# Cross-attention and feed-forward on one core: the second pair's scores directly behind the first pair's on TensorE

## The chip, the cores and the metric

The kernel runs on one core of a Trainium2 chip. The metric is the device time of one execution in microseconds (us). The kernel before takes 650.57 us, the median of three runs (650.09 to 650.79).

## The reference

One layer of cross-attention, then a small feed-forward layer with a router, both with a residual. Cut to what matters:

```python
# x (8, 128, 512), ctx (8, 128, 512); Wq (512, 4096), Wk, Wv (512, 512), Wo (4096, 512)
h = layernorm(x)
kv = concat([ctx, h], axis=1)                        # 256 keys
q = (h @ Wq).reshape(8, 128, 4, 8, 128)              # 4 key heads x 8 query heads each
k, v = (kv @ Wk), (kv @ Wv)                          # (8, 256, 4, 128)
attn = softmax(einsum('bqhgd,bkhd->bhgqk', q, k) / sqrt(128))
x = x + einsum('bhgqk,bkhd->bqhgd', attn, v).reshape(8, 128, 4096) @ Wo
xf = layernorm(x)
routing = softmax(xf @ gate_w.T)                     # 8 routes
x = x + (xf * (routing @ in_scale)) @ sign(weight).T * (routing @ out_scale) + bias
```

All of it is in single precision. The kernel splits each operand of a product into a high and a low part and sums three products of them (high by high, low by high, high by low).

## The kernel before

Each engine runs its own program, and the order in each is written out by hand; semaphores tie them together. After a first part (projections of keys and values, which are parked in memory, and the first queries) come **64 steps**: 4 groups (one for each key head) of 2 quads (4 query heads each) of 8 steps (one for each batch element t). Quads are numbered q = 0 to 7.

A step (g, qd, t) of TensorE, `step` at L1936, runs five blocks in this order:

- `attend` (L1793): probabilities times values of step t, 6 matmuls of 512 columns into av_bank.
- `scores(ahead, 0)` (L1771): the scores of heads 0 and 1 of the quad for the step that lies LEAD = 3 steps ahead, 6 matmuls of 256 columns into bank 0.
- `q_product` (L1735): a part of the **next quad's queries**, 12 matmuls of 512 columns in steps 0 to 5, 6 in steps 6 and 7. They are made by seven products (numbered u = 0 to 6) that VectorE adds up afterwards.
- `scores(ahead, 1)`: the same for heads 2 and 3 into bank 1.
- `project_out` (L1829): the output projection of step t, 12 matmuls of 512 columns.

The last quad has no next one; its steps run `final_step`, where the two pairs of scores stand behind each other in most steps.

`scores` waits for what it reads and overwrites. Its waits (L1773 to L1785), shortened:

```python
elif t % HALF == 0:                                   # HALF = 4, UNITS = 8
    if q > 0 and t == HALF:
        pe.wait_ge(proj_lo, queries(q, (UNITS, UNITS - 2)[p]))
    else:
        pe.wait_ge(proj_lo, queries(q, QH * (t // HALF) + 2 * p + 2))
...
pe.wait_ge(exp_ready[p], steps(g, qd, t))
```

proj_lo counts the units of a quad's queries that are finished. There are eight units, in the order of `c_units` (L277): number 0 to 3 are the four heads for batch elements 0 to 3, number 4 to 7 those for elements 4 to 7. ScalarE makes a unit's high part (`c_half`, L940), VectorE the low part (`c_rest`, L1298), and the end of the latter raises proj_lo. For t = 0, `scores(.., 0)` waits for two units, `scores(.., 1)` for four. In bank p, exp_ready[p] tells that the exponentials of the step before have been read.

VectorE's program for a step (L1486) begins like this, with `ahead` again three steps on:

```python
if t == 5 and not final:
    c_rest(q + 1, 2)
o_scale(g, qd, t)          # waits for attend
row_max(*ahead, 0)         # waits for scores(ahead, 0)
o_rest(g, qd, t)           # waits for ScalarE's copy of what o_scale wrote
...
    if t == 5:
        c_rest(q + 1, 3)
...
turn(*ahead, 0)            # waits for ScalarE's exponentials
row_max(*ahead, 1)         # waits for scores(ahead, 1)
```

Behind `row_max(*ahead, 1)` come the additions that read what `q_product` wrote, then `turn(*ahead, 1)`, `row_recip` and `accumulate` (which waits for the projection). ScalarE's step (L1058) makes the exponentials of the first pair, a copy of the next step's probabilities (`p_half`), and the exponentials of the second pair. SP's step (L499) parks probabilities in memory (it waits for both pairs' `turn`), fetches them for the next step, and loads keys (it waits for both pairs' scores) and values.

Of the kernel before, what the change touches and what calls it, by code (L numbers as in the profile page):

```python
# [27 lines left out]
def xattn_ffn(nc, x, ct, wq, wk, wv, wo, ffn_wt, ffn_b, gate_t, cs, out):  # L28
# [30 lines left out]
    with es:  # L59
# [230 lines left out]
        def step_after(g, qd, t, k):  # L290

            return (g, qd, t + k) if t + k < B else (*quad_after(g, qd, 1), t + k - B)
# [10 lines left out]
        def steps(g, qd, k):  # L303


            return g * (QUADS * B) + (B * qd + k + 1)

        def number(g, qd):

            return g * QUADS + qd  # L310
# [17 lines left out]
        def queries(q, k):  # L328

            return PRE_UNITS + UNITS * q + k  # L330
# [1301 lines left out]
        def _(pe):  # L1632
# [3 lines left out]
            def product(dst, left, right, chunks):  # L1636

                n = 0
                for a, b in ((HI, HI), (LO, HI), (HI, LO)):
                    for c in range(chunks):  # L1640
                        last = nc.tensor.matmul(dst, left(a, c), right(b, c), start=(n == 0),  # L1641
                                                stop=(n == 3 * chunks - 1))
                        n += 1
                return last
# [90 lines left out]
            def q_product(q, u, heads):  # L1735

                piled = u in PILED
                left, right = q_slot(q, u), q_right[u]  # L1740
                for h in heads:
                    done = 2 * (q - 1) + h + 1
                    pe.wait_ge(wq_lo, split(q, u))
                    if u == 0:
                        if q > 1:
                            pe.wait_ge(proj_lo, queries(q - 1, h + 5))
                    elif u == 1:
                        pe.wait_ge(proj_lo, queries(q - 1, h + 7))
                    elif u == 2:
                        pe.wait_ge(p1_copied, done)  # L1750
                        pe.wait_ge(xs_lo, 3)
                    elif u == 3:
                        pe.wait_ge(u2_added, done)
                    elif u == 4:
                        pe.wait_ge(u3_added, done)
                    elif u == 5:
                        pe.wait_ge(proj_lo, queries(q, h + 1))
                        pe.wait_ge(t1_lo, 1)
                    else:
                        pe.wait_ge(c22_added, done)  # L1760
                        pe.wait_ge(u4_added, done)
                    n = 0
                    for a, b in ((HI, HI), (LO, HI), (HI, LO)):
                        for c in range(2):
                            last = nc.tensor.matmul((x_bank if piled else proj_bank)[h][:, :],  # L1765
                                                    left[:, a, c, h * P:(h + 1) * P], right[:, b, c, :],
                                                    start=(n == 0), stop=(n == 5))
                            n += 1
                    last.then_inc(x_ready if piled else z2_ready, 1)

            def scores(g, qd, t, p):  # L1771

                if g == 0 and qd == 0 and t == 0 and p == 1:  # L1773
                    pe.wait_ge(proj_lo, PRE_UNITS + QH - 1)
                    pe.wait_ge(first_lo, 1)
                elif t % HALF == 0:
                    q = number(g, qd)
# [4 lines that stand above are left out]
                j = B * number(g, qd) + t  # L1782
                if p == 0:
                    pe.wait_ge(k_in[j % 2], 16 * (j // 2 + 1))
                pe.wait_ge(exp_ready[p], steps(g, qd, t))  # L1785
                for i in range(2):
                    h = 2 * p + i
                    last = product(s_bank[p][:, i * KEYS:(i + 1) * KEYS],
                                   lambda s, c: qT[:, s, h, t * T:(t + 1) * T],
                                   lambda s, c: kg[:, j % 2, s, :], 1)  # L1790
                last.then_inc(s_ready[p], 1)

            def attend(g, qd, t):  # L1793

                j = B * number(g, qd) + t
                pe.wait_ge(v_in[j % 2], 16 * (j // 2 + 1))
                pe.wait_ge(o_lo, steps(g, qd, t))
                n = 0
                pe.wait_ge(p_hi, steps(g, qd, t + 1))
                for vs, ps in ((HI, p_high), (LO, p_high), (HI, p_low[:, t % 2])):  # L1800
                    if n == 2 * KC:
                        pe.wait_ge(p_lo, steps(g, qd, t + 1))
                    for kc in range(KC):
                        last = nc.tensor.matmul(av_bank[:, :], vg[:, j % 2, vs, kc, :], ps[:, :, kc, :],  # L1804
                                                start=(n == 0), stop=(n == 3 * KC - 1))
                        n += 1
                last.then_inc(av_ready, 1)

            def project_first(g, qd, t, heads):


                pe.wait_ge(acc_ready, steps(g, qd, t))
                pe.wait_ge(o_hi, steps(g, qd, t + 1))
                for h in heads:
                    for w in (HI, LO):
                        if t == 0 and w == LO:
                            pe.wait_ge(wo_lo, count(g, QH, qd, h + 1))
                        elif t == 0:
                            pe.wait_ge(wo_hi, count(g, QH, qd, h + 1))
                        nc.tensor.matmul(wo_bank[:, :], oT[:, HI, h, :], out_weights(g, qd)[:, w, h, :],  # L1820
                                         start=(w == HI and h == heads[0]), stop=False)
                pe.wait_ge(o_lo, steps(g, qd, t + 1))
                for h in heads:
                    last = nc.tensor.matmul(wo_bank[:, :], oT[:, LO, h, :],
                                            out_weights(g, qd)[:, HI, h, :], start=False, stop=False)
                    if t == B - 1:
                        last.then_inc(wo_free, 1)

            def project_out(g, qd, t, heads):  # L1829

                if heads[0] == 0:
                    pe.wait_ge(acc_ready, steps(g, qd, t))
                    pe.wait_ge(o_hi, steps(g, qd, t + 1))
                    pe.wait_ge(o_lo, steps(g, qd, t + 1))
                for h in heads:
                    if t == 0:
                        pe.wait_ge(wo_lo, count(g, QH, qd, h + 1))
                    for s, w in TERMS:
                        last = nc.tensor.matmul(  # L1839
                            wo_bank[:, :], oT[:, s, h, :], out_weights(g, qd)[:, w, h, :],  # L1840
                            start=((s, w) == TERMS[0] and h == 0),
                            stop=((s, w) == TERMS[-1] and h == QH - 1))
                    if t == B - 1 and h < QH - 1:
                        last.then_inc(wo_free, 1)
                if heads[-1] == QH - 1:
                    last.then_inc(wo_ready, 1)
# [89 lines left out]
            def step(g, qd, t, last):  # L1936
                final, ahead = last and qd == QUADS - 1, step_after(g, qd, t, LEAD)
                attend(g, qd, t)
                scores(*ahead, 0)
                if not final:  # L1940
                    q = number(g, qd) + 1
                    if t < PRODUCTS - 1:
                        q_product(q, t, (0, 1))
                    else:
                        q_product(q, PRODUCTS - 1, (t - (PRODUCTS - 1),))
                scores(*ahead, 1)
                if final:
                    project_first(g, qd, t, (0, 1))
                    project_out(g, qd, t, (2, 3))
                else:  # L1950
                    project_out(g, qd, t, (0, 1, 2, 3))
# [119 lines left out]
```

## Time and profile before

| | |
|---|---|
| median of three runs | 650.57 us |
| the profiled execution | 650.22 us |
| its span, first to last instruction | 648.4 us |
| TensorE busy | 641.4 us, 99% of the span |
| VectorE busy | 484.1 us, 75% |
| GpSimd busy | 395.7 us, 61% |
| ScalarE busy | 372.3 us, 57% |
| chain that ended last, TensorE's share | 93% |

The profile lists the instructions of each engine with start and length, and for idle time what ended it. TensorE's matmuls are pipelined: each is listed with its whole length, which overlaps the next one's, and so the distance from start to start is what a matmul costs in a row of them. Weight loads have a queue of their own (PEld) beside the matmuls (PE). DVE is VectorE, ACT is ScalarE, POOL is GpSimd and SPq is the queue of SyncE, which issues the transfers.

### The profile page before, as it was taken

The numbers are of one execution on the slowest core, as the hardware profiler recorded it, in microseconds if no ns is written. First come the engines' busy times: TensorE is split into PE (matmuls) and PEld (weight loads), VectorE is DVE, ScalarE is ACT, GpSimd is POOL, SyncE is SP. The second block draws the span as 40 slices with busy tenths as digits, with TensorE's granted clock in tenths as the row PEclk, the third lists the DMA queues.
The fourth block names the chain that finished last, engine by engine and source line by source line (L and its number), as shares of the span: only waits on it lengthen the run. The fifth ranks groups of instructions, "written<-read, shape, count | busy, mean of one in ns | idle before, by whom it ended". The sixth has DMA issues, their size and how long they took to land.

```text
span 648.4 us, 10949 instructions
## 1 busy us (share of the span) xinstructions
PE 641.4 (99%) x3243; PEld 541.1 (83%) x3243; DVE 484.1 (75%) x913; ACT 372.3 (57%) x917; POOL 395.7 (61%) x314
## 2 busy tenths in 40 slices
PE   8999999999999999999999999999999999999997
PEld 6888888888888888888888888888888888878876
DVE  5752234668887888788878887888788788989866
ACT  4443323765576467556755575567556755656643
POOL 6556663585595459545854585467546756664686
PEclk9999999999999999999999999999999999999999
DMA  8948555777878787778777877777778787676602
GB/s 299 352 184 298 214 201 204 243 266 257 281 248 287 247 280 263 274 254 275 267 258 263 278 252 269 262 274 260 257 266 277 264 291 269 239 255 241 209 32 87
DMA packets 97163, 162.10 MB, mean 250 GB/s; under 512 B 9168, under 2 KB 50384, under 8 KB 96080
## 3 DMA queue, kind: packets, MB, share of 16 engines
q1 hardware_dynamic: 96816, 161.00, 71.6%
q8 instruction: 27, 0.44, 0.3%
q10 hardware_dynamic: 288, 0.39, 0.2%
q14 instruction: 32, 0.26, 0.1%
HBM read 108.81 MB, written 52.56 MB: 249 GB/s over the span
## 4 chain that ended last, share of the span: by engine, by line
PE 93%; DVE 3%; DMA 2%; issue 1%; ACT 1%; DVEq 0%; ACTq 0%; SPq 0%
PE bank L1839 24%; PE bank L1641 23%; PE bank L1765 20%; PE bank L1804 12%; PE bank L1697 6%; PE bank L1915 2%; PE bank L1674 1%; PE bank L1864 1%; DMA p_low<-p_park 1%; PE bank L1820 1%; DMA p_park<-p_turned 1%; PE bank L1651 1%; DVE nmax L1361 0%; DMA raw_a<-in_Wv 0%; PE bank L1883 0%
## 5 line engine op out<-in xcount | busy, mean ns | idle before, releaser
L683 POOL TENSOR_TENSOR p_low<-p_low,p_high 128x1024 fp32r<-128x1024 f32 x64 | 154.0, 2407 | 167.0 <-ACT p_high L822 167.0
L1839 PE MATMUL bank<-wo_pair,oT 128*128 128x512 f32 x672 | 163.0, 391 | 0.1
L973 ACT ACTIVATE prob<-bank,nmax 128x256 f32<-128x256 f32 x256 | 118.9, 471 | 72.1 <-DVE nmax L1361 66.9
L1839 PEld LDWEIGHTS bank<-wo_pair,oT 128*128 128x128 f32 x672 | 122.6, 188 | 23.4 <-issue 0.3
L1641 PEld LDWEIGHTS bank<-kg,qT 128*128 128x128 f32 x768 | 107.9, 190 | 9.5 <-issue 0.2
L1361 DVE TENSOR_REDUCE nmax<-bank 128x2 f32<-128x512 f32 x128 | 87.4, 685 | 37.7 <-PE bank L1641 37.0
L1641 PE MATMUL bank<-kg,qT 128*128 128x256 f32 x768 | 111.5, 282 | 0.0
L1381 DVE STREAM_TRANSPOSE p_turned<-prob 128x512 f32<-128x512 f32 x128 | 90.2, 706 | 26.2 <-ACT prob L973 19.6
L822 ACT ACTIVATE oT<-bank 128x512 fp32r<-128x512 f32 x64 | 38.3, 599 | 111.7 <-DVE bank L1395 111.7
L1765 PE MATMUL bank<-xT,wq_ring 128*128 128x512 f32 x336 | 82.8, 392 | 0.0
L713 POOL TENSOR_TENSOR wq_ring<-raw_a,wq_ring 128x512 fp32r<-128x512 f32 x42 | 54.5, 1297 | 27.7 <-ACT wq_ring L822 27.7
L1765 PEld LDWEIGHTS bank<-xT,wq_ring 128*128 128x128 f32 x336 | 60.9, 189 | 11.1
L1804 PE MATMUL bank<-p_high,vg 128*128 128x512 f32 x256 | 68.7, 390 | 0.0
L822 ACT ACTIVATE p_high<-p_low 128x1024 fp32r<-128x1024 f32 x64 | 67.6, 1057 | 0.0
L1765 PE MATMUL bank<-x_sum,wq_ring 128*128 128x512 f32 x252 | 61.1, 391 | 0.0
L1804 PEld LDWEIGHTS bank<-p_high,vg 128*128 128x128 f32 x256 | 47.9, 188 | 9.7
L1765 PEld LDWEIGHTS bank<-x_sum,wq_ring 128*128 128x128 f32 x252 | 46.0, 188 | 8.7
L1184 DVE TENSOR_TENSOR stage<-bank,stage 128x512 fp32r<-128x512 f32 x32 | 21.8, 686 | 40.1 <-ACT stage L822 40.1
L973 ACT ACTIVATION_READ_ACCUMULATOR prob<-bank,nmax 128x1 f32 x256 | 50.5, 197 | 0.0
L1184 DVE TENSOR_TENSOR oT<-bank,oT 128x512 fp32r<-128x512 f32 x64 | 44.3, 692 | 0.9
L1388 DVE TENSOR_TENSOR acc<-bank,acc 128x512 f32<-128x512 f32 x64 | 43.2, 674 | 0.6 <-PE bank L1839 0.6
L822 ACT ACTIVATE stage<-bank 128x512 fp32r<-128x512 f32 x32 | 19.0, 598 | 41.6 <-PE bank L1641 28.7
(134 smaller groups left out, 972.3 us busy)
## 6 DMA issues: line engine op xcount, KB each, us to landing
p_park<-p_turned SPq DMA_DIRECT2D x64, 512.0 KB, 3.5
p_low<-p_park SPq DMA_DIRECT2D x64, 512.0 KB, 5.4
kg<-k_park SPq DMA_DIRECT2D x64, 256.0 KB, 2.9
vg<-v_park SPq DMA_DIRECT2D x64, 256.0 KB, 3.4
raw_a<-in_Wq SPq DMA_DIRECT2D x32, 256.0 KB, 4.9
v_park<-stage SPq DMA_DIRECT2D x8, 1024.0 KB, 4.5
raw_b<-in_Wo SPq DMA_DIRECT2D x32, 256.0 KB, 4.0
k_park<-stage SPq DMA_DIRECT2D x8, 1024.0 KB, 3.9
```

Of the source, the lines that this page charges most:

```text
L683: nc.gpsimd.tensor_tensor(part, part.bitcast(fp32), p_high[:, :].rearrange("p i c q -> p (i c q)"), ALU.subtract).then_inc(p_lo, 1)
L713: nc.gpsimd.tensor_tensor(slot[:, LO], q_left[u], slot[:, HI], ALU.subtract).then_inc(wq_lo, 1)
L822: return nc.scalar.activation(dst, src, ACT.Copy)
L973: ins = nc.scalar.activation(prob[:, p, j], s_bank[p][:, j * KEYS:(j + 1) * KEYS], ACT.Exp, bias=nmax[:, p, j:j + 1], accum_out=esum[:, t ...
L1184: return nc.vector.tensor_tensor(dst, a, b, ALU.subtract)
L1361: nc.vector.tensor_reduce(nmax[:, p], s_bank[p][:, :].rearrange("p (h k) -> p h k", h=2), AX.X, ALU.max, negate=True).then_inc(max_ready[p ...
L1381: nc.vector.transpose(turned_place(j)[:, :, 2 * p:2 * p + 2, :].rearrange("p k h q -> p h k q"), prob[:, p].rearrange("p h (k e) -> p h k ...
L1388: nc.vector.tensor_tensor(acc[:, t], wo_bank[:, :], acc[:, t], ALU.add).then_inc(acc_ready, 1)
L1641: last = nc.tensor.matmul(dst, left(a, c), right(b, c), start=(n == 0), stop=(n == 3 * chunks - 1))
L1765: last = nc.tensor.matmul((x_bank if piled else proj_bank)[h][:, :], left[:, a, c, h * P:(h + 1) * P], right[:, b, c, :], start=(n == 0), ...
L1804: last = nc.tensor.matmul(av_bank[:, :], vg[:, j % 2, vs, kc, :], ps[:, :, kc, :], start=(n == 0), stop=(n == 3 * KC - 1))
L1839: last = nc.tensor.matmul(wo_bank[:, :], oT[:, s, h, :], out_weights(g, qd)[:, w, h, :], start=((s, w) == TERMS[0] and h == 0), stop=((s, ...
```

## The change

In `step` of TensorE's program, `scores(*ahead, 1)` is called directly behind `scores(*ahead, 0)`, and `q_product` comes after it. Nothing else is changed, on no other engine. In the last quad `q_product` isn't called, so the order there stays as it was.

```diff
                 attend(g, qd, t)
                 scores(*ahead, 0)
+                scores(*ahead, 1)
                 if not final:
                     q = number(g, qd) + 1
                     if t < PRODUCTS - 1:
                         q_product(q, t, (0, 1))
                     else:
                         q_product(q, PRODUCTS - 1, (t - (PRODUCTS - 1),))
-                scores(*ahead, 1)
                 if final:
                     project_first(g, qd, t, (0, 1))
                     project_out(g, qd, t, (2, 3))
```

## Rows read from the trace of the kernel before

**Rows 1.** The page's first part: busy us, share of the span, instructions.

```profile
PE 641.4 (99%) x3243; PEld 541.1 (83%) x3243; DVE 484.1 (75%) x913; ACT 372.3 (57%) x917; POOL 395.7 (61%) x314
```

**Rows 2.** Busy time by stage; columns are named in the first line, PEclk is the granted clock.

```profile
core 0: us, PE busy (x) PEld busy (x) DVE busy (x) ACT busy (x) POOL busy (x), PEclk, DMA share, GB/s
123.00:568.00 445.00, 444.86 (x2269) 379.63 (x2269) 365.09 (x660) 276.30 (x710) 274.93 (x167) 1.00 0.78 266
```

**Rows 3.** TensorE's waits, whole span: us in total, times, longest.

```profile
PE bank L1658 <- DVE scales L1180: 1.5, 1, 1.5
PE bank L1820 <- ACT oT L822: 0.7, 1, 0.7
PE bank L1674 <- ACT wv_pair L822: 0.2, 1, 0.2
```

**Rows 4.** Chain that ended last, from 355 us: start, length, what.

```profile
355.34 1.36 PE bank L1804 x6
356.70 0.71 PE bank L1641 x6
357.42 2.75 PE bank L1765 x12
360.16 0.71 PE bank L1641 x6
360.88 2.75 PE bank L1839 x12
```

**Rows 5.** Timeline ahead of the first quad: start, length, engine, line, operands, count.

```profile
111.96 1.59 PE L1641 MATMUL bank<-kg,qT 128*128 128x256 f32 x12
113.39 2.91 PE L1641 MATMUL bank<-xT,wq_ring 128*128 128x512 f32 x12
```

**Rows 6.** Timeline of step 5 of the quad that begins at 314 us.

```profile
356.09 0.62 PE L1804 MATMUL bank<-p_low,vg 128*128 128x512 f32 x2
356.54 0.88 PE L1641 MATMUL bank<-kg,qT 128*128 128x256 f32 x6
356.74 0.70 DVE L1395 TENSOR_TENSOR bank<-bank,y 128x512 f32<-128x512 f32 x1
357.25 2.91 PE L1765 MATMUL bank<-xT,wq_ring 128*128 128x512 f32 x12
357.45 0.69 DVE L1361 TENSOR_REDUCE nmax<-bank 128x2 f32<-128x512 f32 x1
357.48 0.60 ACT L822 ACTIVATE oT<-bank 128x512 fp32r<-128x512 f32 x1 [1.60 <-DVE bank L1395]
358.11 0.69 DVE L1184 TENSOR_TENSOR oT<-bank,oT 128x512 fp32r<-128x512 f32 x1
358.71 0.68 DVE L1303 SCALAR_TENSOR_TENSOR qT<-bank,qT 128x512 fp32r<-128x512 f32 x1
359.78 0.89 PEld L1641 LDWEIGHTS bank<-kg,qT 128*128 128x128 f32 x6
360.00 0.88 PE L1641 MATMUL bank<-kg,qT 128*128 128x256 f32 x6
```

**Rows 7.** Timeline of a short step: last exponential's end, next step's first scores.

```profile
306.80 0.20 ACT L973 ACTIVATION_READ_ACCUMULATOR prob<-bank,nmax 128x1 f32 x1
...
308.22 0.88 PE L1641 MATMUL bank<-kg,qT 128*128 128x256 f32 x6
```

**Rows 8.** Timeline ahead of the first quad, where scores wait for VectorE.

```profile
108.06 0.29 DVE L1289 SCALAR_TENSOR_TENSOR qT<-bank,qT 128x128 fp32r<-128x128 f32 x1 [1.71 <-ACT qT L933]
...
108.42 0.77 PEld L1641 LDWEIGHTS bank<-kg,qT 128*128 128x128 f32 x6 [0.20 <-issue]
...
109.23 0.62 PE L1641 MATMUL bank<-xT,wq_ring 128*128 128x512 f32 x2
```

**Rows 9.** Timelines of step 5 in the first and in the seventh quad.

```profile
166.69 2.91 PE L1765 MATMUL bank<-xT,wq_ring 128*128 128x512 f32 x12
...
168.16 0.68 DVE L1303 SCALAR_TENSOR_TENSOR qT<-bank,qT 128x512 fp32r<-128x512 f32 x1
...
547.81 2.91 PE L1765 MATMUL bank<-xT,wq_ring 128*128 128x512 f32 x12
...
549.27 0.68 DVE L1303 SCALAR_TENSOR_TENSOR qT<-bank,qT 128x512 fp32r<-128x512 f32 x1
```

**Rows 10.** The first matmuls (timeline), and the stage behind 578 us (as rows 2).

```profile
1.51 3.22 PE L1658 MATMUL bank<-scales 128*128 128x512 f32 x7 [1.51 <-DVE scales L1180]
...
578.00:586.00 8.00, 8.00 (x47) 6.83 (x48) 6.76 (x15) 5.53 (x14) 4.16 (x7) 1.00 0.73 250
```

## Prediction

> **What bounds the kernel now.** I read the engines' busy shares first. TensorE is busy for 641.4 us of 648.4 [rows 1]. Such a share can hide gaps, because the ends of matmuls are modelled, so three more views follow. The table by stage shows that between 123 and 568 us, where the 56 steps of the first seven quads run, TensorE is busy for 444.86 of 445.00 us at a granted clock of 1.00, the 2.4 GHz level; VectorE is busy for 365.09, ScalarE for 276.30 and GpSimd for 274.93 of them [rows 2]. The table of waits has three entries for TensorE in the whole span, and only one lies behind 123 us, in the last quad [rows 3]. The chain of work that ended last is, in this stretch, nothing but matmul blocks end to end: around the step at 355 us a pair's six score matmuls take 0.71 us, the twelve of the queries 2.75, the six of the other pair 0.71, and the projection starts right behind [rows 4]. So in the part that the change touches TensorE is the limit and has no slack. A change of its order can gain only what a seam between two blocks costs, and it loses, in full, every wait that it opens: nothing gives lost TensorE time back later.
>
> **What is moved.** scores(ahead, 1) is six matmuls of 256 columns with six weight loads, its waits, and one increment of s_ready[1]. It issues no DMA. It moves ahead of q_product, the only thing it passes on TensorE's queue; that is twelve matmuls in steps 0 to 5 of a quad and six in steps 6 and 7. Nothing is added or removed, so the matmul work stays as it is. The steps of the last quad already run both pairs in a row, so 56 steps change.
>
> **The seams.** What twelve score matmuls in a row cost can be read ahead of the first quad: they start at 111.96 and the next product at 113.39, 1.43 us [rows 5]. Two separate blocks of six take 2 x (357.25 - 356.54) = 1.42 us [rows 6]. The difference is the rounding of the stamps, 0.01 us, so over 56 steps at most 0.6 us either way. I take 0.
>
> **The waits of the moved scores.** There are two kinds.
>
> First, exp_ready[1]: bank 1 must have been read by the exponentials of the step before. The tightest case is the short steps, 6 and 7. There the exponentials of the second pair end at 306.80 + 0.20 = 307.00, and in the new order the next second pair would start at 308.22 + 0.71 = 308.93 [rows 7]. That leaves 1.93 us. The exponentials don't come later in the new order, as scores, maximum and exponentials of this pair all come forward. Cost 0.
>
> Second, proj_lo, which scores waits on where its step's number in the quad is 0 or 4 (L1776 to L1781). With the lead of three steps, the scores of the next quad's step 0 are issued in step 5 of this one. There the second pair waits until four units of the next quad's queries are split, that is, until VectorE has done c_rest(q + 1, 3). The first pair asks only for two, which were done in steps 2 and 3. And VectorE does c_rest(q + 1, 3) late in step 5: c_rest(q + 1, 2), o_scale, row_max(ahead, 0), o_rest, and only then c_rest(q + 1, 3), in this order (L1489 to L1502). Before, q_product's 2.75 us lay between the two pairs and covered this. After, nothing does. (The other case, number 4, is issued in step 1; there the first pair waits for all eight units and the second for six, so the second adds nothing.)
>
> The step at 355 us gives the price [rows 6]. The attend block ends at 356.09 + 0.62 = 356.71; o_scale starts behind it at 356.74, row_max at 357.45, o_rest at 358.11 behind ScalarE's copy of 357.48 + 0.60 = 358.08, and c_rest(q + 1, 3) at 358.71, to end at 358.71 + 0.68 = 359.39. None of these waits for anything that the change brings forward: the chain hangs on the attend block and on VectorE's own pace. In the new order the second pair would start where q_product starts now, at 357.25. So the operand is 359.39 - 357.25 = 2.14 us late.
>
> To this comes the release, VectorE's end to matmuls at full pace. The same wait in the same function stands once in the trace, ahead of the first quad: the VectorE instruction ends at 108.06 + 0.29 = 108.35, the weight load starts at 108.42, and the product behind the six scores at 109.23 [rows 8]. That is 0.88 us, of which 0.71 are the six matmuls, so 0.17 us for the release. The bounds are 0.07 (VectorE's end to weight load alone [rows 8]) and 0.29 (that plus the 0.22 us from a weight load's start to its matmul's, 359.78 to 360.00 [rows 6]). I take 0.17, as it is the same wait. The stall is 2.14 + 0.17 = 2.31 us, with bounds of 2.21 and 2.43.
>
> It comes once in each quad that has a successor: seven times. The first and the last of the seven show the same lag: q_product starts at 166.69 and 547.81, and c_rest(q + 1, 3) ends at 168.16 + 0.68 = 168.84 and 549.27 + 0.68 = 549.95, so 2.15 and 2.14 us [rows 9]. **Sum: 7 x 2.31 = 16.2 us**, bounds 7 x 2.21 = 15.5 and 7 x 2.43 = 17.0.
>
> **What else waits, and for what.** Behind the stalled wait on TensorE's queue stand the six scores, q_product(q + 1, 5) and the projection of step 5; who waits for those (row_max and turn of the second pair, c22_add, accumulate) comes later with them, and these have no chain of their own that ends later than TensorE's. In the other 49 steps q_product ends 0.71 us later and the second pair's maximum can run earlier. VectorE then does that maximum while it would have waited, and the additions that read q_product's banks start when it now starts the maximum; so it is done with the step some 0.7 us, one such maximum (0.69 us [rows 6]), sooner. The parking of the probabilities that SP issues behind it starts sooner too, and SP's loads of keys, which wait for both pairs, never later. All this feeds TensorE steps ahead, and TensorE waits for none of it now [rows 3]: worth 0.
>
> **The total.** The profiled execution took 650.22 us (a span of 648.4 and 1.8 around it), 0.35 under the median of the runs, 650.57. 650.22 + 16.2 = 666.4, and against the median 666.8; I forecast 666.7.
>
> **The rivals.**
>
> *The clock falls in the stall.* TensorE would stand still for 2.3 us seven times, which it does nowhere between 123 and 568 us now. At the kernel's start its first seven matmuls, after it had done nothing, take 3.22 us [rows 10], or 0.46 each, where the projection's take 2.75 / 12 = 0.23 [rows 4]: half the rate, the 1.2 GHz level. If each stall were followed by such a stretch, it would cost 3.22 - 7 x 0.23 = 1.6 us more, 7 x 1.6 = 11.3 us in all, and the time would be 678. Against it: behind the only gap in the last quad, 0.73 us by the waits, the granted clock stays at 1.00 from 578 to 586 us [rows 3, 10]. That gap is a third of the stall, so it doesn't exclude the rival. The Trainium skill ("TensorE: Matmul & The Clock Gate", section "What's actually happening") has the throttled clock as the idle state and activity as what lifts it; by that rule a long enough stall costs extra behind it, and the time would be this rival's, while no row here shows a gap as long as 2.3 us. Chance 0.04.
>
> *No stall: not slower.* The place is the same wait. If VectorE's split ended 2.31 us sooner against TensorE, the moved scores would pass the wait and only the seams would be left: 650.6, give or take 0.6. It decides at a split that ends by about 357.08, the 357.25 less a release of 0.17. For it speaks that VectorE gains 0.7 us in most steps by the new order. Against it: o_scale needs the attend block, which ends at 356.71, and four VectorE instructions at about 0.66 us from start to start [rows 6] stand between that and the end. Chance 0.04. That the change gains more than the seams (a VectorE chain that holds TensorE somewhere without a sign in the waits) gets 0.02, at about 649: the rows offer only the 0.14 us that TensorE is not busy for [rows 2] and the 0.6 us of the seams, so twice their sum, 1.5 us, is the most I can make of it.
>
> *A second wait opens as well.* If the exponentials of the second pair came some 2.2 us later than now, the 1.93 us of slack on bank 1 would be gone and the short steps, two in each of seven quads, would lose 0.3 us each: 14 x 0.3 = 4.2 us on top, 671. It begins to count from 1.93 us. ScalarE's share of 276 us in 445 [rows 2] speaks against it. Chance 0.04.
>
> **How the numbers follow.** The forecast has 0.86. Its own range is 650.6 plus 15.5 to 17.0, so 666.1 to 667.6, and with 0.6 for the seams and 0.4 for the spread of the runs 665.1 to 668.6. This holds more than 8 in 10, and I round it to 665.0 and 668.8. About 0.2%, 1.3 us, is what a measurement of this kernel can tell from no change. Slower by more than that: 0.86 + 0.04 + 0.04 = 0.94; within it 0.04; faster 0.02.
>
> **What the changed profile would show.** Right: the waits of TensorE get a row for the scores line (L1641) behind VectorE's L1303, seven times, near 2.2 us each and 15 to 16 in total; a full step stays at the sum of its five blocks, 1.36 + 0.71 + 2.75 + 0.71 + 2.75 = 8.28 us [rows 4], in all but step 5, which takes 10.6; VectorE's maximum of the second pair no longer waits for TensorE. Wrong: no such row, so the split came sooner than its place in the order says; steps other than the fifth that grow; a granted clock under 1.00, or matmul starts further apart than 0.23 us behind a stall.

## The result, and the profile after

The changed kernel takes 671.23 us (669.64 to 673.05) against 650.45 for the kernel before, run beside it: a ratio of 1.032, 95% interval 1.0292 to 1.0348. The forecast was 666.7, in a range of 665.0 to 668.8. The direction and the stall were forecast; the time lies above the range.

The profiled execution took 673.05 us, with a span of 670.4. The page's shares of after answer to [rows 1]:

```profile
PE 648.9 (97%) x3243; PEld 546.5 (82%) x3243; DVE 483.2 (72%) x913; ACT 371.6 (55%) x917; POOL 394.6 (59%) x314
```

The instruction counts are those of before. TensorE is busy for 7.5 us longer although its matmuls are the same, and its share falls by two points. So there are two losses: TensorE waits, and some of its work takes longer. The waits of TensorE in the changed kernel (us in total, times, longest), beside [rows 3]:

```profile
PE bank L1641 <- DVE qT L1303: 14.2, 7, 2.0
PE bank L1658 <- DVE scales L1180: 1.5, 1, 1.5
```

The first row is new: seven waits of the scores for VectorE's split, 2.0 us each. In the timeline around one of them, step 5 of the fourth quad, beside [rows 6]:

```profile
366.29 0.87 PE L1641 MATMUL bank<-kg,qT 128*128 128x256 f32 x6
...
368.46 0.68 DVE L1303 SCALAR_TENSOR_TENSOR qT<-bank,qT 128x512 fp32r<-128x512 f32 x1
...
369.19 0.98 PE L1641 MATMUL bank<-kg,qT 128*128 128x256 f32 x6 [2.03 <-DVE qT L1303]
...
370.01 2.91 PE L1765 MATMUL bank<-xT,wq_ring 128*128 128x512 f32 x12
...
372.76 2.88 PE L1839 MATMUL bank<-wo_pair,oT 128*128 128x512 f32 x12
```

From the first pair's start to the queries' start there are 370.01 - 366.29 = 3.72 us, of which the twelve score matmuls take 1.42. The stall is 2.30 us; 2.31 was forecast. VectorE's split ends at 368.46 + 0.68 = 369.14, 2.14 us after 366.29 + 0.71 = 367.00, where the second pair would have started; the other 0.16 us is the release. The queries behind it take 372.76 - 370.01 = 2.75 us, as before.

The stall is the same in each of the seven (2.03 or 2.04 us in the brackets of the timeline); what follows it is not. The table by stage, with one window of 8 us for each stall (columns in the first line; PEclk is the granted clock), shows four stalls with a lower clock behind them and three without:

```profile
core 0: us, PE busy (x) PEld busy (x) DVE busy (x) ACT busy (x) POOL busy (x), PEclk, DMA share, GB/s
166.30:174.30 8.00, 5.96 (x25) 4.92 (x25) 5.26 (x9) 4.10 (x11) 3.87 (x3) 0.79 0.89 298
233.60:241.60 8.00, 5.97 (x25) 4.82 (x24) 6.06 (x11) 4.10 (x11) 4.33 (x3) 0.79 0.71 230
300.80:308.80 8.00, 5.97 (x33) 5.00 (x32) 6.13 (x11) 4.10 (x11) 4.30 (x3) 1.00 0.71 236
366.30:374.30 8.00, 5.97 (x32) 5.04 (x31) 6.25 (x12) 4.11 (x11) 4.14 (x3) 1.00 0.71 231
432.10:440.10 8.00, 5.96 (x26) 4.85 (x25) 5.56 (x9) 4.10 (x11) 4.21 (x3) 0.79 0.70 229
499.40:507.40 8.00, 5.97 (x32) 5.00 (x31) 6.13 (x11) 4.10 (x11) 4.32 (x3) 1.00 0.72 236
565.10:573.10 8.00, 5.97 (x25) 4.81 (x24) 5.77 (x10) 4.62 (x12) 3.98 (x3) 0.79 0.54 173
```

Windows within the queries behind the first and behind the fourth stall show the two levels, 0.50 (1.2 GHz) and 1.00 (2.4 GHz):

```profile
170.50:172.50 2.00, 2.00 (x6) 1.52 (x6) 0.65 (x1) 1.32 (x5) 1.68 (x1) 0.50 0.97 311
370.50:372.50 2.00, 2.00 (x10) 1.67 (x9) 1.30 (x3) 1.54 (x5) 1.87 (x1) 1.00 0.88 278
```

What that costs is read from the chain that ended last, here the pieces behind the first stall and then those behind the fourth (start, length, what):

```profile
169.04 1.38 PE bank L1641 x6
170.42 3.93 PE bank L1765 x12
```

```profile
369.19 0.98 PE bank L1641 x6
370.17 2.75 PE bank L1765 x12
```

The second pair and the queries take 5.31 us behind the first stall and 3.73 behind the fourth: 1.58 us more. The other three stretches at the lower clock cost the same to 0.02 us. Behind the second and the seventh stall the pair takes 0.98 us, as behind the fourth, and only the queries are long, 4.33 and 4.34 us: there the clock fell when TensorE was already at work again.

Last, the same chain at a full step without a wait, beside [rows 4]:

```profile
131.90 1.36 PE bank L1804 x6
133.26 1.43 PE bank L1641 x12
134.69 2.75 PE bank L1765 x12
137.44 2.72 PE bank L1839 x12
140.16 0.91 PE bank L1804 x4
```

The step takes 140.16 - 131.90 = 8.26 us, against 8.28 before. The projection takes 2.72 us where it follows the queries; in [rows 4], behind scores, it takes 2.75.

**The sum of what changed:** seven stalls, 7 x 2.30 = 16.1; four stretches at the lower clock, 4 x 1.6 = 6.4; 56 steps that are 0.02 us shorter, -1.1. That is 21.4 of the 22.0 us by which the span grew. The 0.6 us that is left may lie in three short waits of TensorE that [rows 3] does not have, 0.21 us for GpSimd's p_low at the start of the first quad and 0.15 and 0.30 us for VectorE in the last one, while one of 0.18 us at the kernel's start is gone; that they add up to it is not shown.

The executions timed lie 3.4 us apart, where those of before lie 0.7 apart. Their spans and mean clocks go together: 670.4 at 0.990, 669.2 at 0.991, 668.9 and 667.8 at 0.992. Only the longest of them has a trace, so how many stretches at the lower clock the others had is not shown.

### The profile page after: what moved, and what is told of

Its sections match the earlier page's. It is cut to its first block, busy times and chain, and to the rows that moved or that the text cites. A ratio compares the mean times of both kernels' runs of the same rounds, so it can differ in the third digit from the quotient of the medians.

```text
span 670.4 us, 10949 instructions
## 1 busy us (share of the span) xinstructions
PE 648.9 (97%) x3243; PEld 546.5 (82%) x3243; DVE 483.2 (72%) x913; ACT 371.6 (55%) x917; POOL 394.6 (59%) x314
## 4 chain that ended last, share of the span: by engine, by line
PE 89%; DVE 5%; DMA 2%; issue 2%; ACT 1%; SPq 0%; POOL 0%; DVEq 0%
PE bank L1839 23%; PE bank L1765 21%; PE bank L1641 19%; PE bank L1804 12%; PE bank L1697 6%; PE bank L1915 2%; DMA p_low<-p_park 2%; DVE nmax L1361 1%; DVE bank L1395 1%; PE bank L1674 1%; DVE qT L1303 1%; PE bank L1864 1%; PE bank L1820 1%; ACT prob L973 1%; PE bank L1651 1%
## 5 line engine op out<-in xcount | busy, mean ns | idle before, releaser
L1839 PEld LDWEIGHTS bank<-wo_pair,oT 128*128 128x128 f32 x672 | 126.1, 188 | 26.8 <-issue 0.5
L1641 PE MATMUL bank<-kg,qT 128*128 128x256 f32 x768 | 105.0, 285 | 14.3 <-DVE qT L1303 14.2
L1641 PEld LDWEIGHTS bank<-kg,qT 128*128 128x128 f32 x768 | 101.2, 191 | 20.7 <-DVE qT L1303 15.6
L1361 DVE TENSOR_REDUCE nmax<-bank 128x2 f32<-128x512 f32 x128 | 85.9, 674 | 4.3 <-PE bank L1641 3.6
L1765 PE MATMUL bank<-xT,wq_ring 128*128 128x512 f32 x336 | 88.8, 413 | 0.0
L1765 PEld LDWEIGHTS bank<-xT,wq_ring 128*128 128x128 f32 x336 | 65.3, 202 | 12.8
L1765 PE MATMUL bank<-x_sum,wq_ring 128*128 128x512 f32 x252 | 61.1, 391 | 0.0
L1765 PEld LDWEIGHTS bank<-x_sum,wq_ring 128*128 128x128 f32 x252 | 46.0, 189 | 8.7
```

The lines of the kernel that those rows point to most:

```text
L1361: nc.vector.tensor_reduce(nmax[:, p], s_bank[p][:, :].rearrange("p (h k) -> p h k", h=2), AX.X, ALU.max, negate=True).then_inc(max_ready[p ...
L1839: last = nc.tensor.matmul(wo_bank[:, :], oT[:, s, h, :], out_weights(g, qd)[:, w, h, :], start=((s, w) == TERMS[0] and h == 0), stop=((s, ...
```

## The experiments

Three theories. **A:** all of the loss is the stall in step 5, and the lower clock that follows some of the stalls. **B:** what lies beyond the 16 us of stalls comes from the new order in the other 49 steps. **C:** the clock falls because the two pairs stand together, not because TensorE stands still.

### The old order in step 5, the new one elsewhere

```diff
                 scores(*ahead, 0)
-                scores(*ahead, 1)
+                if final or t != 5:
+                    scores(*ahead, 1)
                 if not final:
                     ...
+                if not (final or t != 5):
+                    scores(*ahead, 1)
```

> The new order in 49 steps, the old one in step 5 of the seven quads. Theory A (all of the loss is the stall of step 5, 7 x 2.3 us, and the lower clock that follows some of these stalls): no wait for VectorE's L1303, granted clock 1.00, and what is left is the seams, 56 steps from 8.28 to 8.26 us: 49 x 0.02 = 1.0 us less than before, 649.5. Rival B (the new order costs in every step, the additions behind the queries come later): the loss beyond the 16 us of stalls stays, 655. Rival C (the clock falls because the pairs stand together, not because of a stall): clock under 1.00 and 655 to 657.

Measured: 649.68 us against 650.65, ratio 0.9988 (0.9979 to 0.9997). TensorE's waits have no row for L1303, and the stage of the 56 steps is as full as in [rows 2]:

```profile
123.00:567.00 444.00, 443.85 (x2269) 379.57 (x2268) 363.58 (x659) 275.61 (x711) 274.16 (x167) 1.00 0.79 267
```

So 49 of the 56 steps are not slower in the new order, they are a little faster: 0.97 us in all, 0.02 a step, as the chain showed. B and C fall for these steps. This version is 21.6 us faster than the changed kernel, and faster than the kernel before by an amount just clear of the measurement's interval.

### The new order in step 5 alone

```diff
                 scores(*ahead, 0)
-                scores(*ahead, 1)
+                if final or t == 5:
+                    scores(*ahead, 1)
                 if not final:
                     ...
+                if not (final or t == 5):
+                    scores(*ahead, 1)
```

> The old order in 49 steps, the new one in step 5 alone. Theory A: seven waits for L1303 of 2.0 us and three or four stretches at the lower clock, 650.5 + 16.1 + 5 to 7 = 672 to 674. Rival B: 666 to 667, the stalls alone. Rival C: 666 to 667 and a clock of 1.00.

Measured: 673.70 us, ratio 1.0359 (1.0345 to 1.0373), as A expected, where B and C expected 666 to 667: with seven of 56 steps changed, the whole loss is there. The profiled execution has four stretches at the lower clock, as that of the changed kernel, and a span of 671.3 us against 670.4; the 0.9 us between them are about what the 49 steps that are not shortened come to. The medians lie 2.5 us apart; the rest of that is in executions without a trace. TensorE's waits are those of the changed kernel:

```profile
PE bank L1641 <- DVE qT L1303: 14.2, 7, 2.0
```

### VectorE's split ahead of o_scale

```diff
                 if t == 5 and not final:
                     c_rest(q + 1, 2)
+                    c_rest(q + 1, 3)
                 o_scale(g, qd, t)
                 ...
-                    if t == 5:
-                        c_rest(q + 1, 3)
```

> The new order in all 56 steps, but VectorE does the split of the fourth unit, c_rest(q + 1, 3), directly behind that of the third, ahead of o_scale. It then ends at about the time at which TensorE wants it. Theory A: stalls of 0.1 to 0.3 us are left, 1 to 2 us in all, no lower clock, 650 to 651.5. Rivals B and C: 655 or more, as the order on TensorE is that of the changed kernel.

Measured: 651.01 us, ratio 1.0005 (0.9995 to 1.0014). TensorE's order is exactly that of the changed kernel, yet the loss is gone. In its timeline (two splits in one row; L1640 and L1764 are L1641 and L1765 of the other kernels, as this one is a line shorter):

```profile
356.33 1.28 DVE L1303 SCALAR_TENSOR_TENSOR qT<-bank,qT 128x512 fp32r<-128x512 f32 x2
...
356.88 1.76 PE L1640 MATMUL bank<-kg,qT 128*128 128x256 f32 x12
...
358.48 2.23 PE L1764 MATMUL bank<-xT,wq_ring 128*128 128x512 f32 x9
```

The splits end at 356.33 + 1.28 = 357.61 and the second pair wants them at 356.88 + 0.71 = 357.59. The twelve scores take 358.48 - 356.88 = 1.60 us, 0.18 over the 1.42: the price of the release alone, which is the 1.3 us in seven steps by which this version is slower than the first. So the order on TensorE is no cost in itself; where the split stands on VectorE is. The pairs stand together in step 5 here, and the granted clock stays at 1.00 (0.999 to 1.000 in the ten executions), so C falls for step 5 too.

### TensorE kept busy through the stall

```diff
                 scores(*ahead, 0)
+                if t == 5 and not final:
+                    pe.wait_ge(exp_ready[1], steps(*ahead[0:2], ahead[2]))
+                    for _ in range(9):
+                        nc.tensor.matmul(s_bank[1][:, :], scales[:, 0, 0:P], scales[:, 0, :],
+                                         start=True, stop=True)
                 scores(*ahead, 1)
```

> The changed kernel, with nine matmuls of 512 columns whose result is overwritten put between the two pairs in step 5, so TensorE works through the stall: 9 x 0.23 = 2.07 us, under the 2.14 that the split is late. Theory A: the time lost in step 5 stays, 16 us, but no lower clock follows: 650.5 - 1 + 16.1 = 665.6 and a clock of 1.00. Rival B: as the changed kernel, 670 to 672, with a clock near 0.99. Rival C: the clock near 0.99 as well, 670 to 672.

Measured: 665.41 us, ratio 1.0231 (1.0217 to 1.0245); A expected 665.6, B and C 670 to 672. Behind the filler (L1943) the pair and the queries run at full rate in the timeline, and the granted clock over the stage is 1.00:

```profile
362.69 0.87 PE L1641 MATMUL bank<-kg,qT 128*128 128x256 f32 x6
363.40 2.21 PE L1943 MATMUL bank<-scales 128*128 128x512 f32 x9
365.60 0.97 PE L1641 MATMUL bank<-kg,qT 128*128 128x256 f32 x6
366.41 2.90 PE L1765 MATMUL bank<-xT,wq_ring 128*128 128x512 f32 x12
369.14 2.88 PE L1839 MATMUL bank<-wo_pair,oT 128*128 128x512 f32 x12
```

```profile
123.00:580.00 457.00, 457.00 (x2320) 388.56 (x2318) 361.70 (x655) 272.75 (x703) 272.12 (x166) 1.00 0.77 257
```

From the first pair's start to the queries' start there are 366.41 - 362.69 = 3.72 us, as in the changed kernel: the delay is the same, filled or not. Filled, no stretch at the lower clock follows, and the kernel is 671.23 - 665.41 = 5.8 us faster than the changed one, some 3.6 stretches of 1.6 us. That separates the two terms: the late operand costs 16 us, TensorE's standing still another 6.

### The length of the stall

Three kernels, each the changed one with `c_rest(q + 1, 3)` at another place in VectorE's step 5. What they tell apart: whether longer stalls are followed by the lower clock more often (A1), or any stall in some of the cases (A2).

```diff
 # the first of the three; the line goes from behind o_rest to here
                 o_scale(g, qd, t)
+                if t == 5 and not final:
+                    c_rest(q + 1, 3)
                 row_max(*ahead, 0)
```

> The changed kernel with VectorE's split of the fourth unit moved up behind o_scale, two instructions sooner. By the rows of before the split ends at 357.45 + 0.68 = 358.13, 0.88 us late, and the stall is 0.88 + 0.17 = 1.05 us, 7.4 us in all: 649.5 + 7.4 = 656.9 if the clock stays at 1.00. Theory A1 (the longer a stall, the more of the seven are followed by the lower clock, and short ones by none): 657, clock 1.00. Rival A2 (any stall is followed by it in about four of seven cases): 657 + 6 = 663, clock 0.99.

```diff
                 row_max(*ahead, 0)
+                if t == 5 and not final:
+                    c_rest(q + 1, 3)
                 o_rest(g, qd, t)
```

> The same with the split behind row_max, one instruction sooner than in the changed kernel. It ends at 358.11 + 0.68 = 358.79, 1.54 us late; stall 1.71 us, 12.0 us in all, 661.5 at full clock. Theory A1: fewer stalls than in the changed kernel are followed by the lower clock, none to two of seven, 661.5 to 665. Rival A2: four of seven, 668.

```diff
                 turn(*ahead, 0)
+                if t == 5 and not final:
+                    c_rest(q + 1, 3)
                 row_max(*ahead, 1)
```

> The same with the split one instruction later than in the changed kernel, behind the first pair's transpose, which waits for ScalarE's exponentials until about 359.1. The split ends near 360.4, 3.2 us late; stall 3.3 us, 23.4 us in all, 673 at full clock. Theory A1: all seven stalls are followed by the lower clock, each at some 1.7 us, 12 us: 685. Rival A2: four of seven, 680.

Measured, beside a kernel before of 651.15 us: 655.98, ratio 1.0076 (1.0061 to 1.0091); 660.89, ratio 1.0153 (1.0138 to 1.0168); 685.11, ratio 1.0516 (1.0493 to 1.0539). The rows of the scores around the wait in the fourth quad's step 5, in this order:

```profile
358.69 0.87 PE L1641 MATMUL bank<-kg,qT 128*128 128x256 f32 x6
360.23 0.98 PE L1641 MATMUL bank<-kg,qT 128*128 128x256 f32 x6 [0.67 <-DVE qT L1303]
361.05 2.91 PE L1765 MATMUL bank<-xT,wq_ring 128*128 128x512 f32 x12
```

```profile
360.88 0.87 PE L1641 MATMUL bank<-kg,qT 128*128 128x256 f32 x6
363.14 0.98 PE L1641 MATMUL bank<-kg,qT 128*128 128x256 f32 x6 [1.38 <-DVE qT L1303]
363.95 2.91 PE L1765 MATMUL bank<-xT,wq_ring 128*128 128x512 f32 x12
```

```profile
371.41 0.87 PE L1641 MATMUL bank<-kg,qT 128*128 128x256 f32 x6
375.44 1.37 PE L1641 MATMUL bank<-kg,qT 128*128 128x256 f32 x6 [3.16 <-DVE qT L1303]
```

and the stage of the 56 steps in each:

```profile
123.00:575.00 452.00, 447.13 (x2276) 381.31 (x2275) 364.22 (x663) 276.07 (x711) 275.52 (x168) 1.00 0.78 263
```

```profile
123.00:580.00 457.00, 447.06 (x2274) 381.17 (x2274) 364.96 (x664) 276.01 (x711) 275.60 (x168) 1.00 0.78 260
```

```profile
123.00:598.00 475.00, 452.89 (x2254) 386.00 (x2253) 361.26 (x653) 271.77 (x700) 271.10 (x165) 0.97 0.74 247
```

The first two stalls are 361.05 - 358.69 - 1.42 = 0.94 us (1.05 expected) and 363.95 - 360.88 - 1.42 = 1.65 us (1.71 expected). The clock stays at 1.00, and the times are the stalls' sum: 651.15 - 1.1 + 7 x 0.94 = 656.6 and 651.15 - 1.1 + 7 x 1.65 = 661.6, 0.6 and 0.7 over what was measured. In the third, the second pair starts 375.44 - 371.41 - 0.71 = 3.32 us late; with the 0.11 us that it loses itself behind a wait (2.30 against 369.19 - 366.29 - 0.71 = 2.19 in the changed kernel) that is 3.43, or 24.0 in seven steps. Stalls alone would give 651.15 - 1.1 + 24.0 = 674.1. The other 11.0 us are 7 x 1.57: the lower clock behind all seven, at the price found above. A2 falls, A1 holds for these lengths. The evidence for the short ones is thinner than seven cases sound: the stalls of one execution come at equal distances (64.29 us in the first kernel, 65.00 in the second), so they are not independent of each other. That such lengths are never followed by the lower clock is not shown. Why the changed kernel's 2.3 us are followed by the lower clock in four cases and not in three is not settled by these runs.

## Why the prediction missed

**What bounds the kernel** held: nothing gave the lost TensorE time back. Where the stalls, the stretches at the lower clock and the seams are added up, the sum comes within some 0.7 us of the time measured.

**The seams** were called 0, at most 0.6 us either way. They gain 1.0 us (first experiment). The step compared twelve scores with two times six, which indeed cost the same; but the move also changes what stands ahead of the projection, and there lies the 0.02 to 0.03 us a step. A seam has to be priced at each block that gets a new neighbour.

**The waits** held. exp_ready[1] opened no stall, and c_rest(q + 1, 3) opened seven. The operand is late by 2.14 us, as forecast, and the release takes 0.16 us where 0.17 was forecast; the fill and the shifted splits show that this term stands by itself.

**The step that failed** is the rival "The clock falls in the stall", with a chance of 0.04 and the condition that each stall be followed by such a stretch; in the sum of the total it stood at nothing. Its mechanism is what happened, in four of the seven stalls of the profiled execution: 4 x 1.6 = 6.4 us. With this term the span of that execution comes out, 648.4 + 16.2 + 6.4 - 1.1 = 669.9 us against 670.4 measured. The forecast lacks 671.23 - 666.7 = 4.5 us against the median, 5.6 with the 1.1 of the seams; at 1.6 us each that would be 3.5 stretches (an estimate, as the other executions have no trace). The signs that the prediction gave for being wrong, a granted clock under 1.00 and matmul starts further apart than 0.23 us behind a stall, are both in the tables above. Two things were wrong in it. The chance was argued from a gap of 0.73 us [rows 3, 10], and the text said itself that a third of the stall excludes nothing; the stalls of 0.94 and 1.65 us show that short gaps indeed say nothing of one of 2.3. And the rival was made all or nothing, seven stretches or none, so that its time of 678 stood outside the range as one unlikely lump; the case with some of the seven, which filled the space between 667 and 678, was not in the list. The price was near, 1.6 us for one stretch from the kernel's first matmuls [rows 10] and 1.58 measured, but in part by luck: that a stretch behind a stall is as long as the one at the start had no row for it, and the start was read as the lower level from its rate alone, as the granted clock of that stretch, 1.40 to 4.80 us, reads 1.00. The rule that the prediction cited from the Trainium skill ("TensorE: Matmul & The Clock Gate", section "What's actually happening") has the throttled clock as the idle state and work as what lifts it. The trace agrees behind four stalls, 0.50 in the queries behind the first; behind the other three it stays at 1.00.

**"No stall"** did not come, as its text argued: VectorE did gain on its second maximum, which waits little now, but the split hangs on the attend block. With the split put ahead of that (third experiment) its time came, 651.0 where the prediction had 650.6. **"A second wait opens"** did not occur: no other row of any size is among TensorE's waits.

## What to carry to other kernels

An operation moved forward on a full engine meets its operands' makers at an earlier point of their programs: look up, for each wait of the moved operation and each value that the loop gives it, where the maker stands in its own order; one step of eight held the whole loss here. Price a stall of TensorE as the wait and, where it is as long as here (2.3 us and more), as a stretch at the lower clock behind it that may come in some of the cases, with a range that reaches over all counts of them. If the wait must stay, move the maker's instruction ahead of what it does not need (here three places up, and the loss was gone), or keep the old order in the one step that pays.

## What was not expected of the hardware

Stalls of the same length, 2.03 to 2.04 us by the waits, in the same step of the same loop, were followed by a lower granted clock (0.79 over 8 us) in four cases and by 1.00 in three. In two of the four it fell only after TensorE had run the next six matmuls at the full rate. And the executions of this kernel spread over 3.4 us, with a mean clock that goes with the time. At 0.94 and 1.65 us none of seven was followed by it, at 3.43 us all seven. Nine matmuls without use in the stall, which cost nothing where TensorE waits anyway, saved 5.8 us.
